# A chunked linear recurrence: heads as row tiles of TensorE, both scalings on VectorE, decays on GpSimd

## The diff under test

The two heads of a block become two row tiles: a level issues one product for each head, with 64 rows, and the two write different PSUM banks. `rbd` and ScalarE's copies of r are gone; TensorE reads r itself, with a stride. VectorE scales both r and k right after a level. GpSimd makes the decays of larger blocks and r times k, for the chunk ahead. The state keeps only the 64x64 squares of the heads, and its update is two wide operations instead of sixteen small ones. Four PSUM banks become two pairs. The step is arranged anew by slots, one for each level, the projection of a chunk ends one step earlier, and the turning of k moves into the next step.

```diff
-        rbd = sb("rbd", [P, 2, CB, 2 * HALF])
-        state = sb("state", [P, 2, CB, P])
+        state = sb("state", [P, 2, CB, HEAD])
-        ps_a = [ps(f"a{n}", [P, 512]) for n in range(4)]
-        ps_o = [ps(f"o{n}", [P, 512]) for n in range(2)]
+        ps_a = [ps(f"a{n}", [P, 2, 512]) for n in range(2)]
+        ps_o = ps("o", [P, 2, 512])
...
         @block.gpsimd
-                for l in range(LEVELS if has(i) else 0):
-                    scale_k(i, parity, l)
+                if has(i) and has(i, -1):
+                    block_decays(i, pair, parity, 1, range(LEVELS))
+                    products(i, pair, parity, 1)
...
         @block.vector
+            def scale_k(i, parity, l):
+                dve.wait_ge(a_done.sem, a_done.now(i, l))
...
+                left = halves(kb[:, parity], l)[:, :, :, 0, :]
+                right_decay = decay_view(parity, l)[:, :, 1::2]
+                dve.tensor_tensor(left, left, by(right_decay, left.shape), ALU.mult).then_inc(k_done.sem, 1)
...
+            def decay_state(i, parity):
...
+                kept = state[:, parity]
+                dve.tensor_tensor(kept, state[:, 1 - parity], by(decay_view(1 - parity, LEVELS)[:, :, 0], kept.shape),
+                                  ALU.mult).then_inc(s_decayed.sem, 1)
+            def add_state(i, parity):
...
+                dve.tensor_tensor(kept, kept, ps_s[:].rearrange("p (b m) -> p b m", m=HEAD), ALU.add
+                                  ).then_inc(s_added.sem, 1)
...
             def body(i, pair, parity):
                 for l in range(LEVELS):
+                    if l == 0 and has(i, 4):
+                        add_input(i, pair, parity, 0)
+                    if l == 5 and has(i, 4):
+                        add_input(i, pair, parity, 1)
+                    if has(i):
+                        scale_r(i, parity, l)
+                        scale_k(i, parity, l)
+                    if has(i) and l < LOW:
+                        copy_level(i, parity, l)
...
         @block.scalar
-            def place_r(i, parity, l):
...
-                for j in range(2):
-                    rows = slice(HEAD * j, HEAD * j + HEAD)
-                    right = halves(rb[rows, parity], l)[:, :, :, 1, :]
-                    dst = rbd[rows, (l + parity) % 2, :, HALF * j:HALF * j + HALF]
-                    placed = act.copy(dst.rearrange("p b (n s) -> p b n s", s=1 << l), right)
-                placed.then_inc(rbd_done.sem, 1)
...
         @block.tensor
             def level(i, pair, parity, l):
...
-                        for q in range(P // QUAD):
-                            rows = slice(QUAD * q, QUAD * q + QUAD)
-                            mm = pe.matmul(bank[rows, QUAD * b:QUAD * b + QUAD], kb[:, parity, b, rows],
-                                           placed[:, b, :, QUAD // 2 * q:QUAD // 2 * q + QUAD // 2],
-                                           start=True, stop=True)
+                        n = (QUAD // 2) >> l
+                        for j in range(2):
+                            rows = slice(HEAD * j, HEAD * j + HEAD)
+                            for q in range(P // QUAD):
+                                mm = pe.matmul(bank[QUAD * q:QUAD * q + QUAD, j, HEAD * b:HEAD * b + QUAD // 2],
+                                               kb[rows, parity, b, QUAD * q:QUAD * q + QUAD],
+                                               right[rows, b, n * q:n * q + n], start=True, stop=True)
...
-            PORTIONS = {0: (0, range(12)), 2: (0, range(12, 24)), 4: (1, range(8)), 5: (1, range(8, 16)),
-                        6: (1, range(16, 24))}
+            SECOND = {0: range(6), 1: range(6, 8), 2: range(8, 10), 3: range(10, 18), 4: range(18, 24)}
+            FIRST = {5: range(12), 6: range(12, 24)}
             def body(i, pair, parity):
                 for l in range(LEVELS):
                     if has(i):
                         level(i, pair, parity, l)
+                    if l == 0 and has(i):
+                        bonus_sums(i)
+                    if l == 0 and has(i, 1):
+                        turn_keys(i, parity)
                     if l == 1 and has(i):
                         turn_sums(i)
+                    if l in (1, 2) and has(i, 1):
+                        outputs(i, pair, parity, l - 1)
                     if l == 3 and has(i, 2):
+                        turn_norm(i, parity)
+                    if l in SECOND and has(i, 4):
+                        project(i - 4, parity, 1, SECOND[l])
+                    if l == 4 and has(i, 1):
+                        state_part(i, pair, parity)
+                    if l in FIRST and has(i, 3):
+                        project(i - 3, 1 - parity, 0, FIRST[l])
```

More of the change, by code:

```diff
@@ L918, in recurrence_phase @@
         kw_loaded = [sem(f"kw_loaded{n}") for n in range(2)]
-        rv_loaded = [sem(f"rv_loaded{n}") for n in range(2)]
+        r_loaded = [sem(f"r_loaded{n}") for n in range(2)]
+        v_loaded = [sem(f"v_loaded{n}") for n in range(2)]
         x_loaded = [sem(f"x_loaded{n}") for n in range(2)]
@@ L939, in recurrence_phase @@
         n_done = sig("n_done", 2)
+        s_decayed = sig("s_decayed")
         s_added = sig("s_added")
@@ L981, in steps @@
                     body(2 * pair + parity, pair, parity)
-            for i in range(NCH - 2, NCH + 5):
+            for i in range(NCH - 2, NCH + 4):
                 body(i, i // 2, i % 2)
@@ L999, in weight_pieces, with pair_of, by_bank @@
         def weight_pieces(i):
-            return range(2 * i, 2 * i + 2) if isinstance(i, int) and 2 * i < CB else ()
+            return range(3 * i, min(3 * i + 3, CB)) if isinstance(i, int) and 3 * i < CB else ()
         heads = lambda ap: ap.rearrange("p (h m) -> p h m", m=HEAD)
[L1005 to L1013, removed]
+        LEVEL_USE, KEYS, TURNED = (0, 2, 3, 4, 6, 7, 8), 1, 5
+        def pair_of(parity, use):
+            return ps_a[(parity + use) % 2]
+        def by_bank(ap):
+            return ap.rearrange("p (j x o) r -> p j x o r", j=2, o=2)
         @block.sync
@@ L1051, in body @@
                     load_kw(i, parity, 1)
[L1052 to L1065, removed]
                 if has(i, 3):
@@ L1069, in body @@
                                  ).then_inc(x_loaded[1 - parity], 16)
+                if has(i, -1):
+                    sp.wait_ge(o_done.sem, o_done.now(i - 1))
+                    load_r(i, parity, 1)
+                    sp.wait_ge(s_done.sem, s_done.now(i - 1))
+                    load_v(i, parity, 1)
+                split_load(sp, weight_pieces(i))
+                if has(i, 4):
+                    sp.wait_ge(x1_done.sem, x1_done.now(i - 4))
+                    sp.dma_start(x1_dram[bass.ds((i - 4) * CHUNK, CHUNK), :], xb[:, parity]
+                                 ).then_inc(stored.sem, 16)
             steps(sp, body)
@@ L1075, in _, with block_decays, products @@
         def _(pool):
-            k_done.grant(pool)
+            for s in (p_done, rk_done):
+                s.grant(pool)
             pool.memset(at[:], 0.0).then_inc(zeroed, 1)
[L1079 to L1090, removed]
+            def block_decays(i, pair, parity, of, some):
+                q = (parity + of) % 2
+                pool.wait_ge(kw_loaded[q], 32 * (use_of(pair, parity, of) + 1))
+                pool.wait_ge(k_done.sem, old(k_done, i, 2 - of))
+                pool.wait_ge(s_decayed.sem, old(s_decayed, i, 2 - of))
+                pool.wait_ge(r_done.sem, old(r_done, i, 2 - of))
+                for l in some:
+                    if l:
+                        pool.wait_ge(p_done.sem, p_done.now(i + of, l - 1))
+                    src = decay_view(q, l)
+                    pool.tensor_tensor(decay_view(q, l + 1), src[:, :, 0::2], src[:, :, 1::2],
+                                      ALU.mult).then_inc(p_done.sem, 1)
+            def products(i, pair, parity, of):
+                q = (parity + of) % 2
+                pool.wait_ge(kw_loaded[q], 32 * (use_of(pair, parity, of) + 1))
+                pool.wait_ge(r_loaded[q], 16 * (use_of(pair, parity, of) + 1))
+                pool.wait_ge(d_done.sem, d_done.now(i + of - 1, 0))
+                pool.tensor_tensor(rk[:], rb[:, q], kb[:, q], ALU.mult).then_inc(rk_done.sem, 1)
+            block_decays(0, 0, 0, 0, range(LEVELS))
+            products(0, 0, 0, 0)
             def body(i, pair, parity):
-                for l in range(LEVELS if has(i) else 0):
-                    scale_k(i, parity, l)
+                if has(i) and has(i, -1):
+                    block_decays(i, pair, parity, 1, range(LEVELS))
+                    products(i, pair, parity, 1)
             steps(pool, body)
@@ L1099, in _ @@
         def _(dve):
-            for s in (p_done, cp_done, diag_done, r_done, rk_done, gn, n_done, s_added, y_done, ylo_done, x1_done):
+            for s in (k_done, cp_done, diag_done, r_done, gn, n_done, s_decayed, s_added, y_done, ylo_done, x1_done):
```

(153 more changed lines are left out.)

189 lines of the change are left out of this document (67 added, 122 removed).

## The computation

```python
def step(S, inputs):
    r_t, k_t, v_t, w_t = inputs
    kv = k_t[..., :, None] * v_t[..., None, :]
    out_t = jnp.einsum('bhn,bhnm->bhm', r_t, u[None, :, :, None] * kv + S)
    S = kv + w_t[..., :, None] * S
    return (S, out_t)
_, outs = jax.lax.scan(step, S0, (rh, kh, vh, wh))
out = outs.transpose(1, 0, 2, 3)
out = (out - mean) * jax.lax.rsqrt(var + EPS)      # per head of 64 channels
out = out.reshape(Bq, Tq, Cq) * ln_gamma + ln_beta
out = out * g
return jnp.einsum('bta,ca->btc', out, W_o)
```

## The kernel as it stood

| | before |
|---|---|
| median of 3 runs | 3747.94 us |
| lowest and highest run | 3741.09, 3750.32 us |
| the profiled execution's own time | 3743.32 us |
| its span in the profile | 3741.5 us |
| mean granted TensorE clock | 0.927 |
| TensorE busy (PE) | 3202.9 us (86%) |
| VectorE busy (DVE) | 1940.9 us (52%) |
| ScalarE busy (ACT) | 1295.5 us (35%) |
| GpSimd busy (POOL) | 971.2 us (26%) |
| level products L1455, first to last start | 1992.2 to 3239.1 us |

### Its profile

The page is one execution under the profiler, slowest core; times in us unless marked ns, Lnnn a source line. Parts: engine busy times, 40 slices in busy tenths (PEclk is TensorE's granted clock), DMA queues, the critical chain, the costliest instruction groups (busy, mean ns, idle before and its releaser), DMA issues. The chain is left out here.

```text
span 3741.5 us, 75323 instructions
## 1 busy us (share of the span) xinstructions
PE 3202.9 (86%) x29024; PEld 2389.9 (64%) x29024; DVE 1940.9 (52%) x2994; ACT 1295.5 (35%) x2293; POOL 971.2 (26%) x685
## 2 busy tenths in 40 slices
PE   6999599999999999789994677767777777859999
PEld 2222288888888888668883455555555555648887
DVE  6764355565556445455425665555555555533332
ACT  3553322222223222122214554554455445522221
POOL 1110143433434334234312222212222222101221
PEclk9998599999999999899996799888989988989999
DMA  6543443353335333333314332332233232232221
GB/s 197 165 140 103 140 155 119 124 170 121 126 121 171 123 119 122 113 119 122 122 57 118 97 98 83 102 97 81 81 103 93 85 95 89 74 120 84 90 90 68
DMA packets 332864, 420.74 MB, mean 112 GB/s; under 512 B 32792, under 2 KB 198040, under 8 KB 332600
## 3 DMA queue, kind: packets, MB, share of 16 engines
q1 hardware_dynamic: 332600, 416.80, 34.7%
HBM read 270.43 MB, written 144.71 MB: 111 GB/s over the span
## 5 line engine op out<-in xcount | busy, mean ns | idle before, releaser
L694 POOL TENSOR_TENSOR p_xx<-p_h 128x512 f32<-128x512 f32 x256 | 392.3, 1533 | 1043.6 <-DVE p_prod L746 875.7
L855 PE MATMUL p_out<-p_hi,p_whi 128*128 128x512 f32 x1536 | 604.1, 393 | 5.3 <-DVE p_wlo L733 5.3
L855 PE MATMUL p_out<-p_lo,p_whi 128*128 128x512 f32 x1536 | 605.3, 394 | 0.0
L855 PE MATMUL p_out<-p_hi,p_wlo 128*128 128x512 f32 x1536 | 604.2, 393 | 0.0
L746 DVE SCALAR_TENSOR_TENSOR p_prod<-p_mix,p_maa,p_xx 128x512 f32<-128x512 f32 x256 | 192.0, 750 | 629.3 <-issue 463.9
L807 ACT ACTIVATE p_stage<-p_out 128x512 f32<-128x512 f32 x256 | 153.1, 598 | 775.4 <-PE p_out L855 775.4
L1090 POOL TENSOR_TENSOR r_kb<-r_kb,r_decays 128x512 f32<-128x512 f32 x192 | 222.4, 1158 | 725.2 <-PE r_a L1455 420.6
L1140 DVE TENSOR_TENSOR r_rb<-r_rb,r_decays 128x512 f32<-128x512 f32 x192 | 143.4, 747 | 469.2 <-ACT r_rbd L1276 468.1
L738 DVE TENSOR_TENSOR p_lo<-p_xf,p_hi 128x512 fp32r<-128x512 f32 x256 | 365.0, 1434 | 0.2
L855 PEld LDWEIGHTS p_out<-p_hi,p_whi 128*128 128x128 f32 x1536 | 291.9, 190 | 69.4 <-issue 5.8
L855 PEld LDWEIGHTS p_out<-p_hi,p_wlo 128*128 128x128 f32 x1536 | 291.4, 190 | 64.8
(11 more groups left out here) (137 smaller groups left out, 5271.5 us busy)
## 6 DMA issues: line engine op xcount, KB each, us to landing
p_h<-hT SPq DMA_DIRECT2D x256, 256.5 KB, 2.9
p_factor<-in_factors SPq DMA_DIRECT2D x128, 256.0 KB, 2.8
n_x<-in_hidden SPq DMA_DIRECT2D x32, 512.0 KB, 6.0
hT<-n_h SPq DMA_DIRECT2D x64, 256.0 KB, 2.9
wT<-n_stage SPq DMA_DIRECT2D x64, 256.0 KB, 2.1
kT<-p_stage SPq DMA_DIRECT2D x64, 256.0 KB, 2.1
rT<-p_stage SPq DMA_DIRECT2D x64, 256.0 KB, 2.1
gT<-p_stage SPq DMA_DIRECT2D x64, 256.0 KB, 2.1
```

The source lines that it names most:

```text
L694: pool.tensor_tensor(xx[:, b % 2, :], h[:, b, 0:WIN], h[:, b, 1:WIN + 1], ALU.subtract).then_inc(xx_ready.sem, 1)
L855: mm = pe.matmul(ps_out[n % 4][:], left, right, start=b == 0 and xs is hi and ws is w_hi, stop=b == CB - 1 and xs is lo)
```

## A guess before measuring

TensorE was taken to set the recurrence's pace, partly idle: 28.6 + 3.8 - 1.5 + 2.5 = 33.4 us a step against 38.24. Saving 5.5 us over 32 chunks gave about 3570 us, 8 in 10 between 3460 and 3690 us.

## Measured

The kernel now needs 0.72% less time.

| | before | after |
|---|---|---|
| median | 3746.35 us (4 runs) | 3720.06 us (4 runs) |
| lowest and highest run | 3741.09, 3750.32 us | 3709.38, 3726.11 us |
| span of the profiled execution | 3741.5 us | 3707.6 us |
| mean granted TensorE clock | 0.927 | 0.909 |
| TensorE products, each with one weight load | 29024 | 41312 |

The ratio of after to before is 0.9928, with a 95% interval of 0.9901 to 0.9954: 0.7% faster, 26 us, where 178 us had been forecast (3747.94 - 3570). The time lies above the forecast's range of 3460 to 3690 us. A float32 product of the program stands as two products, each with a weight load, in the trace; counts of products here are those of the trace, as in the prediction's 64 and 128 a level.

A forecast was written before the change was run, and what follows sets the result against it.

The forecast's parts named there:

- the prediction's 64 and 128 a level: TensorE's short products in each of five levels: 64 before, taking 0.76 us, and 128 after the change.
- r's copies and the scalings bound the levels: Recurrence levels: ScalarE's r copies, 8.8 us a step, disappear; both scalings follow a level in about 1.5 us.
- VectorE's own sum: VectorE takes on k's scaling, gives away decays, r times k and sixteen state operations; its sum stays near what it was.
- 2.5 us of idle time are left in a step: TensorE in the recurrence: of about 9.6 us idle a step, 2.5 us stays where VectorE's queue delays a scaling.
- forecast saving of 5.5 us: Recurrence step: saving rounded to 5.5 us because the average step is a little longer; 176 us over 32 chunks.
- five levels cost 3.8 us more: TensorE, five levels: 128 short products each instead of 64, at the same cost each, add 3.8 us of work.
- the clock gets steadier, worth 1.5 us: TensorE's granted clock in the recurrence, mean 0.90 before: steadier after the change, taking 1.5 us off a step.
- The sum of work and clock: TensorE's step: 28.6 us of work, plus 3.8 us for added products, minus 1.5 us for a steadier clock.
- The base of the sum: One measured recurrence step of 38.24 us between level-5 products: 28.6 us work and about 9.6 us idle.
- The strongest way to a slower kernel: Half-row products at 27 ns each: five levels take 17.3 us, the step some 44 us, the kernel about 3900 us.

## Afterwards

### Why the prediction was wrong

The kernel became faster, as forecast, but by 26 us instead of 178 us. The main cause is the supply of TensorE's instructions. The change raised them from 1282 to 2057 a step; they come in blocks of 256, in dense stretches hardly faster than one in 3.5 us, while a level of the new kind uses up a block in some 1.25 us. TensorE's idle time that no semaphore ends grew from 2.3 to 7.3 us a step, 5.0 us or 160 us over 32 chunks. With half as many level products, each streaming four times the columns so that a level took 1.10 to 1.15 instead of 1.26 us, the kernel took 3559.61 us instead of 3720.06 us: at most 24 us of this is the shorter level, and about 136 us came with the missing instructions.

- **That r's copies and the scalings bound the levels, and the change removes this: right.** TensorE's waits for ScalarE's copies, 105 us in a stretch of 900 us, are gone. Both scalings take 0.69 us each after a level, and TensorE waits for hardly any semaphore (1.1 us in that stretch). VectorE's own sum, forecast to stay near what it was, fell from 23.6 to 19.5 us a step.
- **That 2.5 us of idle time are left in a step: the step that failed.** 7.6 us are left, and 7.3 us of them are not VectorE's queue but time in which no semaphore holds TensorE. The sum priced the added products by their time in the array alone. What it left out is that 640 more instructions a step for five levels, and some 775 in all, must also be brought in. The kernel before held the sign, in a list that the prediction doesn't show: 50.3 us of idle time put down to "issue" in 900 us, 40.9 us of it before the first products after the loop's jump. The forecast took 7.1 us of idle time off a step; the mean step lost 3.0 us. This alone makes 4.1 of the 4.8 us by which a step missed the forecast saving of 5.5 us.
- **That five levels cost 3.8 us more, at 12 ns for each short product: too high as work.** At full clock a level went from 0.76 to 1.26 us, which makes 2.5 us a step. The forecast feared the row tiles; 128 products with all rows, in the old kernel split in two, took 1.43 us, longer than the row tiles. The sum also left out that the state, kept as 64x64 squares, makes TensorE's outputs cheaper: those of four of the eight blocks took 3.00 us before and 2.07 us after, so a step gained 1.9 us (the rows of before are below; after, it is from 2803.96 to 2806.03 us). In all, TensorE's busy time weighted by the granted clock went only from 26.7 to 27.2 us a step.

```profile
2820.80 0.49 PE L1492 MATMUL r_o<-r_state,r_rb 128*128 128x128 f32 x2
...
2823.80 0.77 PE L1455 MATMUL r_a<-r_rbd,r_kb 128*32 128x32 f32 x64
```

- **That the clock gets steadier, worth 1.5 us: wrong in direction.** It fell from 0.89 to 0.84 in the recurrence, and TensorE was granted half the clock for 12.7 instead of 8.6 us of a step. Stops were followed by such stretches, though not each of them: 16 products that took 1.11 us took 1.97 us after a stop of 2.51 us. With the data loads cut to an eighth, TensorE's busy time fell from 32.2 to 31.0 us a step at equal work, as the clock rose to 0.89.
- **The sum of work and clock: right by luck.** The forecast added 2.3 us of busy time to a step (3.8 - 1.5), and the mean step gained just that, from 29.9 to 32.2 us. But it is made of 0.5 us more work and 1.8 us lost to the clock: two errors cancelled.
- **The base of the sum.** The step of 38.24 us that was measured was a short one. Two steps make one pass of the loop, and they alternate between about 38 and 43 us; the mean is 40.5 us. As the saving was taken as a difference and rounded up for this from 4.8 to 5.5 us, it cost the forecast 0.7 us a step. The mean step went from 40.5 to 39.8 us.
- **The strongest way to a slower kernel was named as dear products, 27 ns each: not so.** They took 10 ns each (1.26 us for 128). The danger was in their number, not in their time. (By the forecast's own terms that step comes to 33.4 + 17.3 - 7.6 = 43.1 us, not 44.)

Two things share the stops' cost. With the data loads in the loop cut to an eighth and no instruction changed, the kernel took 3624.65 us, 95 us less, while 4.8 of 7.3 us of this idle time stayed. So the transfers make the waiting longer but don't make it. The old kernel with each level product split in two had the number of instructions without row tiles: its idle time of this kind grew from 2.3 to 5.8 us a step and the kernel took 3854.29 us, but its whole idle time didn't grow, since the stops took the place of waits for other engines; it shows where stops come from and not what they cost. Whether the program could be spread evenly enough to hide the supply (projection products, with two instructions in 0.23 us, between the level products) wasn't tried. Nor was anything done about the pause at the loop's jump, 3.6 to 4.9 us before and 3.0 to 4.5 us after.

### What to carry to other kernels

Count an engine's instructions as well as its work when a change cuts operations into smaller ones: here 128 products with their loads are one block of 256 instructions and run in some 1.25 us, while blocks came about 3.5 us apart. Idle time that the profile puts down to "issue", at points 256 instructions apart and shortly after a packet of the instruction queue has landed, is this limit, and waits for other engines can hide it until a change takes them away. Before adding products, ask whether fewer and wider ones cost the array the same: four times the columns in half the products took 1.10 to 1.15 instead of 1.26 us.

### What the runs showed of the hardware

- In the kernel after, a stop for a block of instructions ended 1.2 to 1.65 us after a packet had landed, away from the loop's jump, and nine packets in ten were under way for 0.9 to 1.45 us. Stops away from the jump reached 2.9 us in the loop and 3.65 us before it, and 5.35 us in the old kernel with its level products split. Blocks in close succession were 3.3 to 3.9 us apart in both kernels.
- Products of 16 columns in 64 rows by 32 columns of weights went at 10 ns each (128 in 1.26 us), or 11 ns with one head's alone (64 in 0.72 us), those of 64 columns at 17 ns (64 in 1.10 us), the weight loads included. Splitting a product of 32 columns with all rows into two of 16 hardly made each cheaper: 64 in 0.76 us became 128 in 1.43 us, 12 and 11 ns. The Trainium skill, "TensorEngine Tiling (Array Packing)", section "Instruction Overhead", says that a product of one column takes as long as one of 60, with about 60 cycles of overhead. By that rule 16 and 64 columns would cost nearly the same each, and the trace doesn't agree for products spread over tiles: 10 ns is 24 cycles at 2.4 GHz. The page speaks of the latency of one product, and what shows here is the rate of many.
- Cutting the traffic of the recurrence from 95 to 36 GB/s, with all compute instructions the same, raised the granted clock from 0.84 to 0.89, while the stops got shorter. That the one comes from the other is read from the order of the rows, not tested by itself.
